# Metaformer, two layers on one core: turning the first mixer's input by a DMA, the gates' chunk ends by a DVE transpose, and DVE scaling at the end

### What does this kernel compute?

```
x = x + mixer0(ln(x)); x = ln(x + ffn0(ln(x)))     # layer 0
x = x + mixer1(ln(x)); x = ln(x + ffn1(ln(x)))     # layer 1
mixer0(xn):
  x_m, z = xn @ W_up                    # 256 -> 2 x 512
  xa = silu(conv4(x_m)); q, k = blocks(xa); v = blocks(x_m)
  i, f = gates([q, k, v]); lc = cumsum(log_sigmoid(f))
  D = exp(lc_t - lc_s + i_s - m_t), causal, m = row maximum
  C = (q k^T / 8) * D;  h = C v / max(|sum C|, exp(-m))
  return ((headnorm(h) * w + skip * xa) * silu(z)) @ W_down
ffn(x): mean over tokens -> router -> top 2 of 8 experts (256 -> 512 -> 256), weighted sum
```

### Which lines change?

For units 2 to 7, POOL norms the tokens, ScalarE makes their high fp16 half and POOL the low half, both still by token, and one DMA on SyncE's queue transposes both (128x2048 fp16, 512 KB) into the buffers that `up` reads. It is issued once the halves are there and the values of the unit's four chunks have been read. `turn_x`, `high_x` and `low_x` go for these units. The `heads` matmul goes: DVE spreads the chunk ends over 32 columns, transposes 32x32 blocks and sums groups of 8. `gate_max` becomes the end of `gate_sums`, ahead of `add` and `scaled_keys`. In the last expert layer, DVE centres and scales the last half but one between the tiles of the last half, and POOL keeps the roots and the additions, interleaved.

```diff
+            for u in range(2, NU):                      # SyncE
+                sp.wait_ge(x_low, u - 1)
+                sp.wait_ge(v_ready, TU * (u - 1))
+                sp.dma_start_transpose(xn16[u % 2][:, :, :, :].rearrange("p a k (j t) -> p (a k j) t", t=P),
+                                       unr_last[:, :, :].rearrange("p n c -> p (n c)").bitcast(F16)).then_inc(xt_in[u % 2], 16)
...
-                if m == 0:
+                if m == 0 and u < 2:
                     pe.wait_ge(xt_lo, KC * u + KC)
+                elif m == 0:
+                    pe.wait_ge(xt_in[u % 2], 16 * (u // 2))
...
                     keys(2 * u + 2, 0)
                     keys(2 * u + 2, 1)
-                    heads(u + 1)
                 if on:
                     attend(g + 5)
                 if on:
                     scores(g + 7)
-                if nxt2:
-                    turn_x(u + 2, 0)
-                    turn_x(u + 2, 1)
...
+            def high_split(u):                          # ScalarE, in the place of normalise(u)
+                act.wait_ge(xn_pool, u - 1)
+                if u >= 3:
+                    act.wait_ge(xt_in[(u - 1) % 2], 16 * ((u - 1) // 2))
+                act.activation(xs16[:, 0, :, :, :], xn[:, :, :].rearrange("p j (k t) -> p k j t", k=KC),
+                               ACT.Identity).then_inc(xn_high, 1)
...
+            def normalise(u):                           # POOL, after token_root(2u - 2)
+                if u == 2:
+                    pool.wait_ge(ring_full, full("xt", 1, KC - 1))
+                for j in range(TU):
+                    t = pool.tensor_scalar(xn[:, j, :], X[:, TU * u + j, :], rstd[:, j:j + 1], xbias[:, j:j + 1],
+                                           ALU.mult, ALU.add)
+                t.then_inc(xn_pool, 1)
+                pool.drain()
+
+            def low_x(u):                               # POOL, after low_h(2u - 1)
+                pool.wait_ge(xn_high, u - 1)
+                for k in range(KC):
+                    t = pool.tensor_tensor(xs16[:, 1, k, :, :], xn[:, :, k * P:(k + 1) * P], xs16[:, 0, k, :, :],
+                                           ALU.subtract)
+                t.then_inc(x_low, 1)
...
-                dve.tensor_copy(tops[R, :], bank("heads", u)[R, 0:2 * TU]).then_inc(heads_read, 1)
+                dve.drain()
+                dve.transpose(turned[R, :], ends[R, :])
+                dve.drain()
+                dve.tensor_reduce(tops[R, :], turned[R, :].rearrange("p (c h) -> p c h", h=NH), AX_X, ALU.add)
...
-        roots(LAST - 1)
-        tail(LAST - 1)
+        roots(LAST - 1)                                 # last expert layer, POOL
+            for n in range(TH):
+                last_root(n)
+                finish(LAST - 1, n, (z_ready, tile(LAST - 1, n + 1)), z_done)
+                if n >= 1:
+                    finish(LAST, n - 1, (zl_ready, n), zl_done)
...
+            centred(LAST, n)                            # last expert layer, DVE, for each tile n
+            if out is not None:
+                if n == 0:
+                    dve.wait_ge(y_rstd, LAST)
+                scaled(LAST - 1, n, z_ready)
```

More of the change, by code:

```diff
@@ L49 @@
 GROW = 96
-FILL_GATES, FILL_PARTS = 8, 0
+FILL_PARTS = 8
 PC_TAP, PC_CB, PC_NW, PC_SKIP = 0, TAPS, TAPS + 1, TAPS + 2
@@ L143, in mixer0 @@
         gb = sb("gb", [64, 1])
-        head_sel = sb("head_sel", [64, TU + 64])
+        head_sel = sb("head_sel", [64, TU + NR])
         sel = sb("sel", [GROW, NR, P], BF16)
@@ L169, in mixer0 @@
         row_r, row_l, row_n, row_i, row_m = (sb("row_" + n, [GROW, P]) for n in "rlnim")
-        dm, ends, tops = sb("dm", [64, ND]), sb("ends", [64, 2 * TU]), sb("tops", [64, 2 * TU])
+        dm, ends, turned = sb("dm", [64, ND]), sb("ends", [64, 2 * NR]), sb("turned", [64, 2 * NR])
+        tops = sb("tops", [64, 2 * TU])
         own, start, peak = sb("own", [64, TU]), sb("start", [64, 1]), sb("peak", [64, TU])
@@ L180, in mixer0 @@
         unr_last = sb("unr_last", [P, 4, C])
+        xs16 = unr_last[:, :, :].rearrange("p n c -> p (n c)").bitcast(F16).rearrange(
+            "p (a k j t) -> p a k j t", a=2, k=KC, j=TU)
         den, vsum, vroot = (sb(n, [P, 2 * NH]) for n in ("den", "vsum", "vroot"))
@@ L202, in mixer0 @@
             "gk_hi", "gk_lo", "ga_hi", "ga_lo", "gvx_hi", "gvx_lo", "wvx_hi", "wvx_lo"))
-        gate_n, ends_ready, heads_read = sem("gate_n"), sem("ends"), sem("heads_read")
+        gate_n = sem("gate_n")
         init_done, consts_hi = sem("init_done"), sem("consts_hi")
         ring_full = sem("ring_full")
+        x_low, xn_pool, xn_high = sem("x_low"), sem("xn_pool"), sem("xn_high")
+        xt_in = [sem(f"xt_in{i}") for i in range(2)]
         x_stats, x_rstd, xn_ready, xt_hi, xt_lo = (sem(n) for n in ("x_stats", "x_rstd", "xn", "xt_hi", "xt_lo"))
@@ L250, in freed @@
                 return gate_in, at[0] + 1
-            if kind == "heads":
-                return heads_read, at[0] + 1
             if kind == "kf":
@@ L340, in _ @@
                 sp.wait_ge(x_in[b], 16)
+            for u in range(2, NU):
[3 more added lines that the diff above has]
+                                       unr_last[:, :, :].rearrange("p n c -> p (n c)").bitcast(F16)).then_inc(xt_in[u % 2], 16)
+            for i in range(2):
+                sp.wait_ge(xt_in[i], 16 * (NU // 2 - 1))
         @block.tensor
@@ L395, in gates @@
                 t.then_inc(ring_full, 1)
[L397 to L402, removed]
             def values(k):
@@ L630, in _ @@
             pe.wait_ge(wvx_lo, 1)
-            keep_busy(pe, av[:, 0:P], K["ident"], FILL_GATES)
-            heads(0)
             values(0)
             up(1, 0)
+            keep_busy(pe, av[:, 0:P], K["ident"], FILL_PARTS)
             log_weights(0)
-            keep_busy(pe, av[:, 0:P], K["ident"], FILL_PARTS)
             columns(0)
@@ L987, in _ @@
                 if nxt2:
-                    normalise(u + 2)
+                    high_split(u + 2)
                 if u == 0:
@@ L1010, in _ @@
                     token_norm(2 * u - 2)
-                if nxt2:
-                    high_x(u + 2, 0)
-                    high_x(u + 2, 1)
                 if nxt:
@@ L1044, in x_root @@
                 pool.wait_ge(x_stats, u + 1)
-                if u >= 1:
+                if u in (1, 2):
                     pool.wait_ge(xn_ready, TU * u)
@@ L1170, in _ @@
                     token_root(2 * u - 2)
+                if nxt2:
+                    normalise(u + 2)
                 if on:
@@ L1178, in _ @@
                     low_h(2 * u - 1)
+                if nxt2:
+                    low_x(u + 2)
                 if on:
@@ L1273, in gate_sums @@
                 dve.tensor_tensor(row_i[R, :], row_i[R, :], row_n[R, :], ALU.add)
-                dve.tensor_scalar(ends[R, TU:], head_sel[R, 0:TU], row_n[R, P - 1:P], -1.0, ALU.mult, ALU.mult)
+                dve.tensor_scalar(ends[R, NR:], head_sel[R, TU:], row_n[R, P - 1:P], -1.0, ALU.mult, ALU.mult)
                 dve.drain()
@@ L1277, in gate_sums @@
                 dve.drain()
-                dve.tensor_scalar(ends[R, 0:TU], head_sel[R, 0:TU], row_m[R, P - 1:P], None,
-                                  ALU.mult).then_inc(ends_ready, 1)
+                dve.tensor_scalar(ends[R, 0:NR], head_sel[R, TU:], row_m[R, P - 1:P], None, ALU.mult)
                 if u >= 1:
@@ L1285, in gate_sums @@
                     dve.memset(dm[R, 0:1], -1.0e30)
-            def gate_max(u):
-                dve.wait_ge(ring_full, full("heads", u))
-                dve.tensor_copy(tops[R, :], bank("heads", u)[R, 0:2 * TU]).then_inc(heads_read, 1)
+                dve.drain()
+                dve.transpose(turned[R, :], ends[R, :])
+                dve.drain()
+                dve.tensor_reduce(tops[R, :], turned[R, :].rearrange("p (c h) -> p c h", h=NH), AX_X, ALU.add)
                 dve.drain()
@@ L1509, in _ @@
             gate_sums(0)
-            gate_max(0)
             max_rest(0)
@@ L1581, in _ @@
                 if nxt:
-                    gate_max(u + 1)
                     max_rest(u + 1)
@@ L1591, in _ @@
                     weigh(g + 7)
-                if nxt2:
-                    low_x(u + 2, 0)
-                    low_x(u + 2, 1)
                 if on:
@@ L1745, in experts @@
              "uf_lo h_full g_ready h_lo b2_ready ub_ready y_full y_read y_stats y_rstd z_ready z_done "
-             "x_out v_var v_root u_first w1_q0 w1_q1 w1_q2").split()
+             "x_out v_var v_root u_first zl_ready zl_done w1_q0 w1_q1 w1_q2").split()
     (small_in, lg_full, sm_max, sm_exp, r_rw, ld_full, sm_max2, sm_exp2, r_top, r_exp, r_wexp, wc_full, idx_ok,
@@ L1749, in experts @@
      uf_lo, h_full, g_ready, h_lo, b2_ready, ub_ready, y_full, y_read, y_stats, y_rstd, z_ready, z_done,
-     x_out, v_var, v_root, u_first, *w1_q) = (sem(L + n) for n in names)
```

(59 more changed lines are left out.)

### Where does the old version spend its time?

One profiled execution on the slowest core, in us unless ns is written; L12 is line 12 of the kernel. 1 busy time (PEld: TensorE's weight loads), 2 busy tenths in 40 slices (PEclk: granted clock), 3 DMA queues, 4 the chain that ended last, 5 costly groups with the idle time before them and its releaser, 6 DMA issues.

```text
span 1224.9 us, 24526 instructions
## 1 busy us (share of the span) xinstructions
PE 1103.1 (90%) x8868; PEld 797.0 (65%) x8868; DVE 895.6 (73%) x2184; ACT 756.2 (62%) x1488; POOL 725.8 (59%) x790
## 2 busy tenths in 40 slices
PE   5888988899898988998899999999989989899995
PEld 4566766767576766777566667666656567567664
DVE  5668878787778878777566765788888786666644
ACT  5666766768575766662666666474747552776661
POOL 2124555555455645667158897665666664378885
PEclk9898988899998999898899999999999999999998
DMA  9000000000000000000420200062515242223101
GB/s 299 1 1 2 2 1 1 2 2 1 2 1 2 2 1 2 2 1 1 139 92 30 91 2 1 5 117 51 105 35 105 52 93 62 97 78 113 36 18 52
DMA packets 98344, 52.05 MB, mean 42 GB/s; under 512 B 70884, under 2 KB 93544, under 8 KB 98000
## 3 DMA queue, kind: packets, MB, share of 16 engines
q1 hardware_dynamic: 97808, 49.89, 15.9%
q10 hardware_dynamic: 416, 0.59, 0.2%
HBM read 29.50 MB, written 4.19 MB: 28 GB/s over the span
## 4 chain that ended last, share of the span: by engine, by line
POOL 14%; PE 13%; issue 10%; POOLq 8%; DVE 3%; ACT 2%; DVEq 2%; SPq 0%; DMA 0%
PE ps L87 4%; PE ps L89 4%; PE ps L88 4%; POOLq L2618 2%; POOL y L2035 2%; POOL u L2054 2%; POOL y L2021 2%; POOL y L2018 2%; POOLq L2625 2%; POOL m_y L2626 2%; POOL X L2024 2%; POOLq L2056 1%; POOLq L2643 1%; POOL v_sm L2605 1%; POOLq L2010 1%
## 5 line engine op out<-in xcount | busy, mean ns | idle before, releaser
L87 PE MATMUL ps<-w,hp 128*128 128x256 f16 x768 | 210.2, 274 | 13.2 <-ACT m_y L2553 5.0
L88 PE MATMUL ps<-w,hp 128*128 128x256 f16 x768 | 210.1, 274 | 0.0
L89 PE MATMUL ps<-w,hp 128*128 128x256 f16 x768 | 210.1, 274 | 0.0
L2176 DVE TENSOR_TENSOR hp<-ps,hp 128x512 f16<-128x512 f32 x128 | 87.4, 688 | 81.6 <-ACT ps L1959 81.3
L1958 ACT ACTIVATE hp<-ps,b 128x512 f16<-128x512 f32 x128 | 89.0, 695 | 53.8 <-PE ps L89 52.3
L830 ACT ACTIVATE m_dbuf<-m_lw,m_cols 128x128 f32<-128x128 f32 x256 | 73.0, 375 | 55.4 <-PE m_lw L483 55.1
L87 PE MATMUL ps<-uf,w 128*128 128x512 f16 x256 | 97.1, 379 | 5.6 <-DVE uf L2151 3.1
L87 PEld LDWEIGHTS ps<-w,hp 128*128 128x128 f16 x768 | 75.4, 98 | 34.2 <-issue 6.9
L89 PE MATMUL ps<-uf,w 128*128 128x512 f16 x256 | 97.1, 379 | 0.0
L88 PE MATMUL ps<-uf,w 128*128 128x512 f16 x256 | 97.0, 379 | 0.0
L1066 POOL TENSOR_TENSOR m_xs<-m_xa,m_xs 128x512 f32<-128x512 f32 x28 | 36.0, 1286 | 86.1 <-ACT m_xs L839 84.7
(11 more groups left out here) (409 smaller groups left out, 3491.8 us busy)
## 6 DMA issues: line engine op xcount, KB each, us to landing
s<-in_e_w SPq DMA_DIRECT2D x30, 512.0 KB, 4.3
out<-X SPq DMA_DIRECT2D x7, 512.0 KB, 2.9
X<-in_x SPq DMA_DIRECT2D x3, 1024.0 KB, 11.3
sb<-in_e_b SPq DMA_DIRECT2D x16, 128.0 KB, 6.3
X<-in_x SPq DMA_DIRECT2D x2, 512.0 KB, 7.5
m_sz<-in_blocks SPq DMA_DIRECT2D x1, 1024.0 KB, 8.2
s<-in_e_w SPq DMA_DIRECT2D x8, 128.0 KB, 2.2
m_sel<-in_sel SPq DMA_DIRECT2D x1, 768.0 KB
```

The lines of the kernel that those rows point to most:

```text
L87: pe.matmul(out, a[0], b[0], start=start, stop=False)
L88: pe.matmul(out, a[0], b[1], start=False, stop=False)
L89: return pe.matmul(out, a[1], b[0], start=False, stop=stop)
L2176: dve.tensor_tensor(hp[:, h % 2, 1, j, :], bank(i)[:, :], hp[:, h % 2, 0, j, :], ALU.subtract).then_inc(h_lo, 1)
```

### What were the times without the change?

| engine | busy us | share of the span |
|---|---|---|
| TensorE (PE) | 1103.1 | 90% |
| VectorE (DVE) | 895.6 | 73% |
| ScalarE (ACT) | 756.2 | 62% |
| GpSimd (POOL) | 725.8 | 59% |

### Faster or slower?

Faster: a run takes 1.5% less time than it did.

The changed kernel took 1205.85 us (median, 1204.64 to 1207.02), the kernel before 1224.82 us beside it: a ratio of 0.985, 95% interval 0.9821 to 0.9879, so 19.0 us or 1.5% faster. The prediction was 1201 us, in a range of 1183 to 1228. The profiled execution of the changed kernel took 1204.64 us, its span is 1202.8 us.

A forecast was written before the change was run, and what follows sets the result against it. The first mixer was taken as bound by TensorE's order of work, busy or held by its own waits nearly all the time. The sum was 1225.5 - 20 - 5 = 1200.5 us, predicted as 1201 us, range 1183 to 1228.

The forecast's parts named there:

- TensorE's transposes, counted at 10 us: First mixer: the 8 input transposes go from TensorE, 1.69 us in the unit shown, six units, about 10 us.
- The 23.8 us of waits that were to go: First mixer, 100 to 590 us: TensorE waits at the heads matmul and first product on the turned input, all removed.
- The 6.2 us for the low half of the input: First mixer: the first product on the turned input was held 6.2 us by its low half; this wait goes.
- The removal of the heads matmul as a gain: First mixer: heads matmul was held 11.4 us by chunk ends and 6.2 us by a bank; removal ends these waits.
- GpSimd's new work and the DMA: First mixer units: norming 4 x 1.22 us hidden in 7.40 us idle; DMA barely fits a window of some 9.7 us.
- a slower kernel near 1250 us: First mixer: a 20 us transposing DMA makes TensorE stand about 10 us in six units; slower by over 1%: 0.16.
- The end, counted at 5 us: Program end: DVE's 6.29 us idle behind GpSimd's tail; with the tail shared, last tile follows TensorE, about 5 us.
- 20 us were counted for the first mixer: First mixer: 20 of 34 us counted, since ring banks and DVE's gate work will end some waits moved up.
- The 34 us: First mixer: the full gain before the cut, from 23.8 us of waits and about 10 us of transposes.

### Why the time came out near the forecast, and which steps were wrong

The changed kernel is 19.0 us faster, where 24.5 us were forecast. The main cause is the new way of the first mixer's input: GpSimd norms it and one DMA turns it, in place of transposes on TensorE into PSUM banks that ScalarE and DVE had to empty in the stretch of each unit where these work on the gates. This also makes the removal of the heads matmul pay. The turning by DMA alone gave 7.6 us (1215.16 us, ratio 0.9933), the new gates alone cost 13.4 us (1236.15 us, 1.0113), the new end alone changed nothing that the times show (1222.79 us, 0.9994), and all three gave 19.0 us (0.985). So the parts don't add, and with the DMA in place the rest brings 0.8% more: 0.9933 to 0.985, some 10 us, of which the end can be at most 2.8 us. Which part of the old way held the kernel, the time in the queues of ScalarE and DVE or the two banks of the ring that the transposes claimed in each unit, no run parts.

**TensorE's transposes, counted at 10 us.** Wrong as a reason in the changed kernel. With 8 transposes put back on TensorE in each of six units, without a bank of the ring, it took 1205.41 us, no more than without them: in one unit TensorE stands 3.05 us for DVE right behind that place, and the wait shrank to 2.01 us. Over the six middle units its idle time fell from some 40 us to 34.7 us, and the stretch stayed at 383.0 us. Work in front of a wait that stays is free. For the kernel that still has the heads matmul this was not tried.

**The 23.8 us of waits that were to go.** Their place went, most of their time did not. The 17.6 us of waits at the heads matmul reappear as 18.3 us at the next matmul that claims a bank behind DVE's gate work (`turn`, which transposes the attention's output). TensorE's idle time over the middle units is 42.5 us before and some 40 us after, once the 36 matmuls that the trace after lacks there are counted as work. What fell was its busy time, 356.1 to some 343 us, and 11.0 us of that are the transposes (9.2) and the heads matmul (1.8). Slow spells of TensorE did not go, they moved: the mean of a product with the attention's state fell from 314 to 295 ns, but that of a `values` product (the values of a chunk) rose from 397 to 411 ns. With `scaled_keys` and `add`, which free the banks that `turn` wants, put ahead of the gate work, the wait moved once more, to 21.1 us at `values`, and the kernel took 1209.08 us. In all three places what TensorE waits for comes out of DVE's gate chain or behind it. That fits this chain as the wall, but no run made it shorter.

**The 6.2 us for the low half of the input.** These went, but the forecast read them at the wrong matmul. It put them at the first product on the turned input; in the groups of the trace before, 100 to 590 us, all of them stand at `values` (`m_wvx`), which reads an input that was turned one unit earlier:

```profile
L87 PE MATMUL m_g<-m_wvx,m_xn 128*128 128x512 f16 x56 | 22.1, 395 | 6.2 <-DVE m_xn L1233 6.2
```

By the order of claims, `values` takes the bank four claims back, and that is the one which the transposes had filled and DVE's low half empties. So this was a wait for a bank and not for data.

**What the forecast did not price.** It gave no term to the work that goes from ScalarE and DVE. With dummy work put in its old places, the kernel took 1246.28 us, 41 us more, with `columns`, which hands the gates on to the next unit's attention, held 20.6 us for an operation of DVE. The kernel before never waits for that operation there, and the dummies ran longer than the old work (1426 ns against 685 ns for each subtraction). So this shows that time in these queues can move the end, not how much of the 19.0 us it is.

**The removal of the heads matmul as a gain.** Wrong by itself: it made the kernel 13.4 us slower while TensorE still turned the input. The halves of the input come from ScalarE and DVE as late as before, so TensorE's arriving early buys nothing. The waits gather right ahead of `values` and `up` (the first projection): those for the low half rose from 6.2 to 11.4 us, and the mean of a `values` product from 397 to 431 ns. In one unit the waits were 1.65, 1.17 and 2.30 us, and the products after them took 0.63 us instead of 0.38 us. That this pattern is the whole 13.4 us was read from the trace and not tried by itself; the two profiled executions are only 8.2 us apart (spans of 1233.1 and 1224.9 us), and the new order on DVE came with it.

**GpSimd's new work and the DMA.** Right: norming took 3.13 us for four chunks (4.9 us counted), with 5.82 us of idle time left (7.40 us before), and the DMA lands in 4.3 us, some 8 us before the projection reads what it brings in the one unit looked at, where the forecast had it fit barely. The forecast held that no row had a transposing DMA. That was a miss: the list of DMA issues of the page before has 32 of them in the second mixer, with 4.3 us to landing:

```profile
hp<-hp SPq DMA_TRANSPOSE x32, 4.3
```

By its call, `pt16[:, t % NF]` with 2 x 8 x 128 fp16 in each of 128 partitions, one is of the same 512 KB. That row would have closed the way to a slower kernel near 1250 us (10 us in each of six units on top of 1200.5 us make 1260 us). The Trainium skill, "VectorE: DVE Perf Modes", section "The three transpose paths", gives 1309 ns for one 128x128 bf16 block by this path; 16 blocks one after another would make an estimate of 20.9 us. The trace has 4.3 us for the 16 blocks in one instruction, so that figure can't be multiplied by the blocks.

**The end, counted at 5 us.** The traces bear out the mechanism, at a smaller size. With the end changed alone, the last gelu starts as before (1200.16 against 1200.13 us), the last addition 4.7 us earlier (1216.83 against 1221.51 us), and the span ends 3.5 us earlier; the last store's issue ends 1.6 us behind that addition, where it was 0.4 us. In the changed kernel the end comes 21.4 us behind the start of the last gelu, where it was 24.8 us, so 3.4 us earlier. The median times with this end alone show a ratio of 0.9994 (0.9977 to 1.0012). The term was too large: 3.4 us in the traces, at most 2.8 us in the times.

That the total came close is in part luck. The two profiled executions are 22.1 us apart, 18.7 us of it ahead of the last gelu, where 20 us were counted for the first mixer. The 34 us had been cut to these 20 for waits that would come back, and such waits did come back; but no row gave the 20, and the 34 held 10 us of TensorE's work that is free in the changed kernel and 17.6 us of waits that only moved.

### What carries over to other kernels?

A wait that ends last at one instruction is worth its length only if what is behind it is ready earlier too; follow the bank or buffer that the next claim needs, and look at which queue empties it. Take the detour out of the queues and banks that stand between two stages of the chain that ends the waits (here the gates), then remove the stop, and measure the parts alone: one of them may cost time until the other is there. Before an operation is called unpriced, search the whole page for it, the DMA list too. Before idle times of two traces are compared, hold the counts of matmuls and weight loads against each other: here missing records alone looked like 5.4 us of idle time.

### What was not expected of the hardware?

One DMA instruction on SyncE's queue turned 128x2048 fp16 from SBUF to SBUF, and it had landed 4.3 us after its issue, all six within 4.3 to 4.4 us. A DVE subtraction of 128x512 fp32 with both inputs in SBUF (the dummies) took between 691 and 2404 ns in one kernel, where the one that reads PSUM took 678 to 693 ns in the kernel before. In one unit of the changed kernel, after the stop of 3.05 us and the transposes of `turn`, TensorE's first three 512-column products took 0.63 us each, and from the fifth on 0.38 us; with the new gates alone, all twelve products of `values` and `up` behind the three stops took 0.61 to 0.63 us. The mean granted clock of the middle stretch was 0.94 before, 0.96 in the changed kernel and 0.93 with either of the two parts alone.
